# Two-layer audio tower: chains spread over steps, a leading front end, pair-wise feed-forward and array-tiled attention products

## The diff under test

The pipeline has 40 steps, and what happens in a step is arranged anew. In the first seven steps the front end does four hidden groups and up to two y tiles a step, with two PSUM banks for the hidden layer, and then two groups and one tile; it ends in step 25 or 26. Centering, scaling and shifting of y are two DVE instructions; before, it was one on DVE and two on POOL. Scores begin one step earlier than before and the transposed probabilities belong to the next step; the probabilities are scaled ahead of the product. The first expert's feed-forward goes by pairs (a unit is two feature groups of one pair), starts in step 8, and from step 29 four units a step run, of the first and the second expert. Scores use 64 by 64 tiles of the PE array, eight matmuls a tile instead of four. Heads use 128 by 32 tiles, sixteen matmuls with 64 moving columns that give the transposed result directly, and the transposes of it are gone.

```diff
-LAST_STEP = TILES + 5
-FIRST_FREE = 2 * (LAST_STEP - 9)
-GROUPS = CHUNKS * KT * EXPERTS
+FAST = 7
+GROUPS = KF * PAIRS
+Y_END = TILES - FAST + 1
+DENSE = Y_END + 3
+LAST_STEP = TILES + 7
+EARLY = 6
+
+
+_ahead = (DENSE - 7) // 2
+SEQ = [(0, True, p) for p in range(_ahead)]
+for _i in range(PAIRS - _ahead):
+    SEQ += [(1, True, _i), (0, True, _ahead + _i)]
+SEQ += [(1, True, _i) for _i in range(PAIRS - _ahead, EARLY)]
+PAIR_SEQ = len(SEQ)
+SEQ += [(1, False, c) for c in range(EARLY // 2, CHUNKS)] + [(e, False, c) for e in (2, 3) for c in range(CHUNKS)]
+UNITS = [(n, f) for n, (_, pair, _) in enumerate(SEQ) for f in range(KT // 2 if pair else KT)]
+FIRST_UNIT = [UNITS.index((n, 0)) for n in range(len(SEQ))] + [len(UNITS)]
+TILES_OF = [2 if pair else TPC for _, pair, _ in SEQ]
+TILES_BY = [sum(TILES_OF[:n]) for n in range(len(SEQ) + 1)]
+CHUNK_UNIT = FIRST_UNIT[PAIR_SEQ]
+DENSE_UNIT = 2 * (DENSE - 8) + 1
+LINEAR = DENSE_UNIT + 4 * (LAST_STEP - DENSE) + 3
+LAST_USE = {e: max(n for n, q in enumerate(SEQ) if q[0] == e) for e in range(EXPERTS)}
...
+def turned_groups(s):
+
+    if s < FAST:
+        return [KF * s + i for i in range(4)]
+    g = KF * FAST + 2 * (s - FAST)
+    return [g, None, None, g + 1] if g < GROUPS else [None] * 4
+
+
+def y_tiles(s):
+
+    if 1 <= s <= FAST:
+        return 2 * s - 2, 2 * s - 1, None
+    t = s + FAST - 2
+    return None, None, t if 2 * FAST <= t < TILES else None
+
+
+def y_before(s):
+
+    return 0 if s < 1 else min(2 * (s - 1), 2 * FAST) if s <= FAST + 1 else max(2 * FAST, min(TILES, s + FAST - 2))
+
+
+def unit_slots(s):
+
+    if s < DENSE:
+        a, d = 2 * (s - 8) + 1, 2 * (s - 7)
+        return a if a > 0 else None, None, None, d if d >= 0 else None
+    a = DENSE_UNIT + 4 * (s - DENSE)
+    return a, a + 1, a + 2, a + 3
...
+def h_bank(gi):
+    return 5 if gi >= KF * FAST or gi % 2 == 0 else 1
+
+
+def f_bank(i):
+    if i < DENSE_UNIT:
+        return 0
+    return (0, 5)[i % 2] if i <= LINEAR else (0, 5, 6)[(i - LINEAR) % 3]
...
+            def load_pair(q):
+                n = SEQ.index((1, True, q))
+                if q >= 2:
+                    sp.wait_ge(f1_sum, FIRST_UNIT[SEQ.index((1, True, q - 2)) + 1])
+                sp.wait_ge(x2_stored[q % 2], 32 * (q // 2 + 1))
+                for i, t in enumerate(x2_of(n)):
+                    sp.dma_start(t.bitcast(F32), x2_dram[q // 2, i, :, :, PC * (q % 2):PC * (q % 2 + 1)]).then_inc(x2_pair_back[q % 2], 16)
...
+            def y_center(t):
+                if t is None:
+                    return
+                dve.wait_ge(y_sum, t + 1)
+                ps_y = psum[:, y_bank(t), 0:D]
+                nc.vector.bn_stats(y_stats[:, :], ps_y).then_inc(y_st_ok, 1)
+                dve.wait_ge(y_st_ok, t + 1)
+                nc.vector.bn_aggr(y_mv[:, :], y_stats[:, :]).then_inc(y_mv_ok, 1)
+                if t == 0:
+                    dve.wait_ge(ld_norm, 32)
+                if t == 8:
+                    dve.wait_ge(wp_lo_ok, 2)
+                if t == 12:
+                    dve.wait_ge(wkvd_sum, 1)
+                dve.wait_ge(y_mv_ok, t + 1)
+                nc.vector.scalar_tensor_tensor(out=tile_rows(t), in0=ps_y, scalar=y_mv[:, 0:1], in1=gamma_b[:, :],
+                                               op0=ALU.subtract, op1=ALU.mult).then_inc(y_cent, 1)
+
+            def y_scale(t):
+                if t is None:
+                    return
+                dve.wait_ge(y_rstd_ok, t + 1)
+                dve.wait_ge(y_cent, t + 1)
+                nc.vector.scalar_tensor_tensor(out=tile_rows(t), in0=tile_rows(t), scalar=y_rstd[:, 0:1], in1=beta_b[:, :],
+                                               op0=ALU.mult, op1=ALU.add).then_inc(h0_ok, 1)
...
                     nc.vector.reciprocal(row_inv[:, :], row_sum[:, :]).then_inc(inv_ok, 1)
+                    dve.wait_ge(inv_ok, n4 + 1)
+                    nc.vector.tensor_tensor(probs[:, n4 % 2, :, 0:S], probs[:, n4 % 2, :, 0:S], row_inv[:, :].unsqueeze(2).broadcast_to([P, HEADS, S]),
+                                            ALU.mult).then_inc(probs_ok, 1)
...
-                    for clip in range(2):
-                        rows = slice(HALF * clip, HALF * (clip + 1))
-                        last = nc.vector.tensor_tensor(
-                            o_sb[rows, :, :].rearrange("p (h e) d -> p h e d", e=2), ps_pv[rows, :, clip, :, :],
-                            row_inv[rows, :].rearrange("p (h e) -> p h e", e=2).unsqueeze(3).broadcast_to([HALF, HEADS // 2, 2, DH]),
-                            ALU.mult)
-                    last.then_inc(o_ok, 1)
...
-                after(pe, h_ok, gi)
-                after(pe, y_normed, ys)
+                after(pe, h_ok, gi - 1 if gi < KF * FAST else gi)
+                if gi >= KF * FAST:
+                    after(pe, y_cent, ys)
...
+                for g in range(2 if pair else 1):
+                    ft = 2 * f + g if pair else f
+                    dst = ps_f(i)[:, PC * g:PC * (g + 1)] if pair else ps_f(i)
+                    for k in range(KD):
+                        last = split_product(dst, w_hi[:, k, ft * P:(ft + 1) * P], w_lo[:, k, ft * P:(ft + 1) * P],
+                                             hi[:, k, :], lo[:, k, :], k == 0, k == KD - 1)
                 last.then_inc(f1_sum, 1)
...
-                    for c in range(QUADS):
-                        last = nc.tensor.matmul(ps_sc[:, c // 2, (c % 2) * HPQ * S:(c % 2 + 1) * HPQ * S], q_bd[:, n5 % 2, c, :],
-                                                k_exp[:, c, :, :].rearrange("p h k -> p (h k)"), start=True, stop=True)
+                    for m in range(KD):
+                        for odd in range(2):
+                            for clip in range(2):
+                                rows = slice(HALF * odd, HALF * (odd + 1))
+                                last = nc.tensor.matmul(ps_sc[HALF * clip:HALF * (clip + 1), odd, m, :, :].rearrange("p h k -> p (h k)"),
+                                                        q_sb[rows, m, 2 * (n4 % 2) + clip, :],
+                                                        k_exp[rows, 2 * m + clip, :, :].rearrange("p h k -> p (h k)"), start=True, stop=True)
                     last.then_inc(sc_sum, 1)
...
-                    for h in range(HEADS // 2):
-                        last = nc.tensor.matmul(ps_pv[:, h, :, :, :].rearrange("p b e d -> p (b e d)"), pT[:, h, :],
-                                                v_bd[:, n5 % 2, h, :, :, :].rearrange("p b e d -> p (b e d)"), start=True, stop=True)
+                    for m in range(KD):
+                        for clip in range(2):
+                            for j in range(HEADS // 4):
+                                odd, hp = divmod(j, 2)
+                                h = 4 * odd + 2 * m + hp
+                                last = nc.tensor.matmul(ps_oT[32 * j:32 * (j + 1), m, HALF * clip:HALF * (clip + 1)],
+                                                        v_bd[:, n5 % 2, 4 * m + j, clip, :, :].rearrange("p e d -> p (e d)"),
+                                                        pT[:, h, HALF * clip:HALF * (clip + 1)], start=True, stop=True)
...
-                    pe.wait_ge(o_ok, n5 + 1)
-                    for k in range(KD):
-                        last = nc.tensor.transpose(ps_oT[:, k * P:(k + 1) * P],
-                                                   o_sb[:, k * P // DH:(k + 1) * P // DH, :].rearrange("p h d -> p (h d)"), ident[:, :])
-                    last.then_inc(o_turned, 1)
...
+                hidden(turned[2], 0)
+                second_layer(ub if dense else ua)
+                first_layer(ud)
+                if dense:
+                    second_layer(uc)
+                hidden(turned[3], y_before(s + 1))
```

More of the change, by code:

```diff
@@ L280, in step @@
             def step(s):
-                if s % 2 == 0 and 2 <= s // 2 + 1 < PAIRS:
-                    load_x(s // 2 + 1)
-                if s == 6:
+                for p in range(3, PAIRS):
+                    if x_pair(s + 1) == p:
+                        load_x(p)
+                if s == 5:
                     sp.wait_ge(we0_lo_ok, PARTS // 2)
                     sp.dma_start(we_raw0, w12[0, :, WCOLS:]).then_inc(ld_we0, 16)
[L286 to L294, removed]
+                p = (s - 7) // 2
+                if s % 2 and 0 <= p < PAIRS:
+                    sp.wait_ge(x2_lo_ok, 2 * (p + 1))
+                    cols = slice(PC * (p % 2), PC * (p % 2 + 1))
+                    for i, t in enumerate((x2_hi[0], x2_lo[0])):
+                        sp.dma_start(x2_dram[p // 2, i, :, :, cols], t[:, :, cols].bitcast(F32)).then_inc(x2_stored[p % 2], 16)
@@ new lines, in step @@
+                if s == Y_END:
+                    sp.wait_ge(y_sum, TILES)
+                    load_second(1)
+                    sp.dma_start(b2_b[:, :, :].rearrange("p e d -> p (e d)"), b2.partition_broadcast(P)).then_inc(ld_b2, 16)
+                for q in range(EARLY):
```

(179 more changed lines are left out.)

868 lines of the change are left out of this document (423 added, 445 removed).

## The program it belongs to

```python
pair = concatenate([x[:, 0::2], x[:, 1::2]], -1)            # 64 clips, 62 rows, 512
h = tanh(pair @ Wd.T + bd); y = h @ Wp.T + bp
h0 = layernorm(y) * gamma + beta                           # 62 x 256 per clip
z = norm(h0)
q = z @ Wq; lat = (z @ Wk + z @ Wv) @ Wdown; k = lat @ Wupk; v = lat @ Wupv
s = clip(q k^T / 16) * decay                               # 16 heads of 16
h1 = h0 + (softmax(s) @ v) @ Wo
z = norm(h1); u = sigmoid(z @ Wu + bu)
k = clip(ceil(4 u), 1, 4)
y_e = relu(z @ W1[e] + b1[e]) @ W2[e] + b2[e]              # e in 0..3, 256 -> 1024 -> 256
out = h1 + sum_{i<=k} (u / i) y_{(row + i - 1) % 4}
```

## Where the time went without the edit

| quantity | value |
|---|---|
| median of 3 runs | 1232.15 us (1229.68 to 1232.56) |
| profiled execution, its own time | 1223.22 us |
| span of its profile | 1221.4 us |
| PE busy | 1125.4 us (92%) |
| PE weight load busy | 1038.7 us (85%) |
| DVE busy | 663.1 us (54%) |
| ACT busy | 597.4 us (49%) |
| POOL busy | 401.7 us (33%) |
| PE on the chain that ended last | 86% |
| mean granted PE clock | 0.969 |

### One profiled run, no edit

One profiled execution on the slowest core, in us unless ns is written; L12 is line 12 of the kernel. 1 busy time (PEld: TensorE's weight loads), 2 busy tenths in 40 slices (PEclk: granted clock), 3 DMA queues, 4 the chain that ended last, 5 costly groups with the idle time before them and its releaser, 6 DMA issues.

```text
span 1221.4 us, 19415 instructions
## 1 busy us (share of the span) xinstructions
PE 1125.4 (92%) x7624; PEld 1038.7 (85%) x7624; DVE 663.1 (54%) x1303; ACT 597.4 (49%) x1175; POOL 401.7 (33%) x449
## 2 busy tenths in 40 slices
PE   4667789999999999999877999999999999999997
PEld 4557789889989988998766999999999999999997
DVE  3235567776767767676755355554544444433333
ACT  4143555555665565565444454444444444444443
POOL 3366675565576566566423000000000000000000
PEclk9687899999999999999989999999999999999999
DMA  6001010000101010001001311020310211031321
GB/s 185 14 18 52 17 51 18 35 18 18 52 18 51 2 50 18 18 34 70 34 1 58 129 67 35 34 68 34 136 35 34 68 34 37 31 101 50 83 69 34
DMA packets 20559, 58.33 MB, mean 48 GB/s; under 512 B 3058, under 2 KB 7924, under 8 KB 19444
## 3 DMA queue, kind: packets, MB, share of 16 engines
q1 hardware_dynamic: 20468, 57.08, 14.1%
HBM read 44.89 MB, written 12.19 MB: 47 GB/s over the span
## 4 chain that ended last, share of the span: by engine, by line
PE 86%; DVE 4%; issue 4%; ACT 3%; POOL 2%; DMA 0%; SPq 0%; DVEq 0%; ACTq 0%; POOLq 0%
PE psum L793 25%; PE psum L794 24%; PE psum L795 24%; PE psum L957 4%; PE psum L871 4%; PE psum L947 3%; POOL probs L369 1%; PE psum L937 1%; PE psum L969 1%; DVE o_sb L755 1%; PE psum L926 1%; ACT psum L456 1%; PE psum L916 1%; ACT hT L447 1%; PE psum L976 1%
## 5 line engine op out<-in xcount | busy, mean ns | idle before, releaser
L617 DVE TENSOR_TENSOR fh_lo<-psum,fh_hi 128x496 fp32r<-128x496 f32 x256 | 172.7, 674 | 318.5 <-ACT fh_hi L459 316.4
L456 ACT ACTIVATE psum<-psum,b1T 128x496 f32<-128x496 f32 x256 | 165.9, 648 | 358.4 <-PE psum L795 358.1
L793 PE MATMUL psum<-we_hi,fh_hi 128*128 128x256 f32 x1024 | 290.2, 283 | 4.3 <-DVE fh_lo L617 3.1
L795 PE MATMUL psum<-we_hi,fh_lo 128*128 128x256 f32 x1024 | 287.5, 281 | 0.0
L794 PE MATMUL psum<-we_lo,fh_hi 128*128 128x256 f32 x1024 | 287.5, 281 | 0.0
L793 PEld LDWEIGHTS psum<-we_hi,fh_hi 128*128 128x128 f32 x1024 | 194.1, 190 | 14.2 <-DVE fh_lo L617 4.2
L793 PE MATMUL psum<-x_hi,we_hi 128*128 128x496 f32 x512 | 201.4, 393 | 0.3 <-DVE x_lo L719 0.3
L794 PEld LDWEIGHTS psum<-we_lo,fh_hi 128*128 128x128 f32 x1024 | 194.3, 190 | 7.6
L794 PE MATMUL psum<-x_lo,we_hi 128*128 128x496 f32 x512 | 198.5, 388 | 0.0
L795 PE MATMUL psum<-x_hi,we_lo 128*128 128x496 f32 x512 | 197.6, 386 | 0.0
L795 PEld LDWEIGHTS psum<-we_hi,fh_lo 128*128 128x128 f32 x1024 | 194.6, 190 | 0.0
(11 more groups left out here) (138 smaller groups left out, 2055.1 us busy)
## 6 DMA issues: line engine op xcount, KB each, us to landing
x_hi<-x_spill SPq DMA_DIRECT2D x24, 496.0 KB, 3.4
x_lo<-x_spill SPq DMA_DIRECT2D x24, 496.0 KB, 4.5
x_raw<-in_xT_dram SPq DMA_DIRECT2D x16, 496.0 KB, 3.4
we_raw<-in_w_dram SPq DMA_DIRECT2D x6, 1024.0 KB, 6.2
x_spill<-x_hi SPq DMA_DIRECT2D x8, 496.0 KB, 2.6
x_spill<-x_lo SPq DMA_DIRECT2D x8, 496.0 KB, 3.4
out_dram<-resid SPq DMA_DIRECT2D x16, 192.0 KB
resid<-in_w_dram SPq DMA_DIRECT2D x2, 1024.0 KB, 5.4
```

Source lines behind the costliest of these rows:

```text
L456: nc.scalar.activation(ps_f(i), ps_f(i), ACT.Relu, bias=b1T[:, e * KT + f:e * KT + f + 1]).then_inc(f_ok, 1)
L617: nc.vector.tensor_tensor(fh_lo[:, i % SLOTS, :, 0:S], ps_f_clips(i), fh_hi[:, i % SLOTS, :, 0:S].bitcast(F32), ALU.subtract).then_inc(f_l ...
L793: nc.tensor.matmul(dst, lhs_hi, rhs_hi, start=first, stop=False)
L795: return nc.tensor.matmul(dst, lhs_lo, rhs_hi, start=False, stop=last)
```

## Measured

Change in run time: +1.1%.

The changed kernel takes 1238.52 us (median of 9 runs, 1235.12 to 1242.78); beside it the kernel before takes 1223.08 us (9 runs, 1220.49 to 1232.56). The ratio is 1.0109, 95% interval 1.0076 to 1.0143: slower by 1.1%, where 1136 us was forecast. (The forecast started from the 1232 us of the first three runs; the median of all nine runs of the kernel before is 9 us lower.) The spans of the two profiled executions are 1235.7 and 1221.4 us.

The account below looks back on a forecast made before the run. PE was taken to bound the kernel, busy 97.0 of 100 us in the middle, so only less PE work counts there. 1232 - 76 (array tiles) - 47 (front end, run-out) + 27 (tile changes, DVE waits) = 1136 us, range 1092 to 1190.

Parts of the forecast that it names:

- Array tiles: Scores, heads and head-result transposes on PE: small tiles side by side in fours save 30 + 33 + 13 = 76 us.
- small tiles run one after another: Rival for scores and heads: each small tile costs a full matmul, +126 us, about 1325 us; slower by over 0.3%: 0.06.
- Leading front end and fuller run-out: First 200 us filled and clock lifted, 37 us; 10 of 16 idle us in the run-out won; together 47 us.
- More waits for DVE in the middle: Middle steps: DVE takes over POOL's y work and probability scaling as steps shorten, so PE waits some 12 us more.
- The 15 us held back for tile changes: PE array: about 15 us of cost for changes between full and small tiles, two groups a tile, priced by no row.

## Afterwards

### Why the prediction was wrong

**Main cause.** The forecast was 1136 us, and the kernel takes 1238.5. PE has less to do but stands waiting for DVE in the middle of the kernel. The largest wait, 43.2 us, is for one short addition: the result of a pair's feed-forward, 0.86 us of vector work, that has to be taken out of the only PSUM bank of the pairs before the next pair may accumulate there. In DVE's order it stands behind the logit, the row maximum and the softmax shift of another tile. With this addition moved to the start of the step, and nothing else, the kernel takes 1200.4 us, 1.7% faster than before the change instead of 1.1% slower. The forecast also started from 1232 us, where the kernel before takes 1223 by nine runs: it promised 96 us less, and the measured change is 15 us more.

**Array tiles, forecast 76 us: right.** Scores, heads and the transposes of the head result together went from 139.3 to 60.4 us of PE busy time, 78.9 us less; counted from start to start, without the overlap with their neighbours, it is 69 us. The fear that small tiles run one after another did not come true: twice as many head matmuls take 25.4 us instead of 65.6. The Trainium skill, "TensorE: Matmul & The Clock Gate", section "Part 3: Packing small matmuls — row/col tiling", gives a measured speedup of 3.07 times for four row tiles of 32 rows. No run here packs that way, and the scores on four tiles of 64 by 64 come near it: eight matmuls a tile at the old price of four would be 2 x 60.9 = 121.8 us, and 35.0 us is 3.5 times less. The heads did better, 2 x 65.6 / 25.4 = 5.2 times, with 32 columns to load where there were 128; whether that is why was not tested.

**Leading front end and fuller run-out, forecast 47 us: mis-sized.** I took half of the 78 us that the first 200 us lose in idle time and clock (the sum has 37, half is 39), and 10 us of the run-out. Idle time in the first 200 us fell by 4.0 us, and the clock rose only from between 0.83 and 0.86 to between 0.88 and 0.90; busy time weighted, that is an estimated 5 us. The run-out, between 600 and 800 us, gave 8.0 us of idle time, and another 5 us by its clock, which rose from 0.97 to 1.00. Together about 22 us by these windows. From 100 us on DVE is busy 70 of 100 us, and the kind of waits seen in the middle begin there: before 200 us there are 14.1 us of waits for the split of the head result (DVE takes its low part there, for a product in high and low parts) and 10.0 us for the normalized rows.

**More waits for DVE in the middle, forecast 12 us: the step that failed.** DVE takes over work of POOL and the scaling of the probabilities while the step gets shorter. I read its 73 busy of 100 us as room, and priced what it would take over. What it does in which order was not priced. Between 200 and 600 us PE's idle time rose from 16.7 to 70.9 us, 54 us more. And I gave waits no second price: with one or two waits of 2 to 5 us in a step the granted clock fell from 1.00 to between 0.87 and 0.91, another 34 us by the clock's shortfall times the busy time, an estimate. That is 88 us where 12 stood. Nor did the step get shorter: 20.1 us on the mean of 31 steps, after 18.3 before the change. The early addition alone brought the clock back to 0.97 and 0.98 in three of the four windows, and by the same estimate 23 of the about 40 us that came back in that stretch are clock. That also speaks against the small tiles of the array as the cause of the lower clock, since they were all still there.

DVE's load grew by something the forecast did not have, too. The 32 softmax shifts take 61.0 us on it, where they took 37.9, because 24 of them now run against a GpSimd instruction. Before the change the waiting was on the other side: GpSimd's product of y with gamma took 1.54 us on the mean beside 0.73 for its addition of beta, of the same size, some 26 us on an engine with room. The change took that product off GpSimd, and the shift now meets other GpSimd instructions, which start before it: 12 times the expansion of k, for 2.1 to 2.7 us instead of 1.18.

**Order or load.** With vector work of 1.0 us a tile, 32 us in all, left out and the addition left late, the kernel takes 1230.2 us, 8 us less; the two main waits stay at 40.0 and 35.5 us. With the addition and the split of the head result both moved forward it takes 1197.1 us, and then leaving out the same work brings it to 1170.4 us. So first the order holds the kernel, and with the order mended the load of DVE does, at 84 to 88 busy of 100 us. The split moved forward on top of the addition gave 3.3 us only: its wait fell from 53.4 to 7.4 us and came up again at other vector results.

**What stays open.** After the mended order, 61 us lie between 1197 and the forecast. With most of the scaling of the probabilities left out, 27 of them go, as load on DVE; with most of GpSimd's expansion of k left out, which lengthens the softmax shift, 6 go. The rest was not taken apart. How the lower clock follows from the waits is not shown either, only that it rose when the addition moved.

The 14 us between the two spans do add up when PE's trace is taken from start to start, with idle time and clock apart. The array products take 70 us less at full clock and other matmuls 14 us more; the first 200 us and the run-out give back 20 us of idle time and clock (22 by the rounded windows); the middle costs 91 us, 54 idle and 37 clock (34 by the windows). That makes 15. Of the 14 us of other matmul work, an estimated 6 are the changes into small tiles: after a full matmul the first small one starts 0.21 us later, where the next full one starts after 0.12, and there are 64 such places. About 4 are the narrower first-layer products of a pair: at full clock one of 248 columns holds PE for 0.115 us and one of 496 for 0.22, so two narrow ones cost a little more than a wide one. The other 4 have no name. The 15 us held back for tile changes thus had the right size, but by luck: less than half of it is tile changes.

### What to carry to other kernels

When work is taken off the limiting engine, read the order of the engine that feeds it, not its busy share: for each shared buffer find the one instruction that frees it, and put it in front of everything in its queue that could run later. Here that was worth 38 us, where 32 us of work left out behind it was worth 8. Look again when a buffer that was freed every fourth step is freed every second. And price an idle microsecond of PE at more than one, since here waits of a few microseconds in each step came with about a tenth of the clock.

### What the runs showed of the hardware

The clock fell without any long rest: in the middle of the changed kernel the longest wait of PE is 5.6 us. A window of 20 us:

```profile
320.00:340.00 20.00, 16.23 (x152) 15.06 (x151) 15.03 (x30) 9.60 (x22) 6.98 (x9) 0.83 0.01 2
```

PE is busy for 16.2 of 20 us, and part of the window ran at the lower of the two levels, 1.2 GHz. Before the change, with 97 of 100 us busy between 400 and 500 us, the granted clock was 1.00, which is 2.4 GHz.

Vector and GpSimd instructions can hold each other up. The softmax shift has both operands in SBUF. On DVE in the changed kernel:

```profile
345.30 2.73 DVE L905 TENSOR_TENSOR probs<-probs,row_max 128x992 f32<-128x992 f32 x1
```

and on POOL at that time:

```profile
345.13 1.84 POOL L486 TENSOR_TENSOR k_exp<-k_cp,headmask 128x992 f32<-128x992 f32 x1
```

The shift takes 1.18 us otherwise; it lasts as long as the rest of the GpSimd instruction (1.67 us) and then some 1.06 us more. Behind a shorter one, of 0.66 us from 364.69 us on, the shift that starts at 364.75 us lasts the remaining 0.60 us and 1.06 us more, 1.66 us in all. Before the change it was the other way round. DVE came first:

```profile
412.64 1.18 DVE L711 TENSOR_TENSOR probs<-probs,row_max 128x992 f32<-128x992 f32 x1
```

and POOL second:

```profile
412.81 1.63 POOL L379 TENSOR_TENSOR resid<-resid,gamma_b 128x256 f32<-128x256 f32 x1 [0.66 <-DVE resid L707]
```

The shift took its 1.18 us and the GpSimd instruction waited; the like one behind it took 0.74 us. The Trainium skill, "SBUF — State Buffer", section "SBUF: two separate sides", calls the pair of ports that the two share an exclusive lock: whichever starts first has it for the whole instruction. It says so of a vector instruction with two SBUF inputs and a GpSimd instruction that reads SBUF, which these are. The trace agrees in both directions. With most of GpSimd's expansion left out no shift took over 1.66 us.
